# Local attention in blocks of 32 queries by 64 keys, queries projected per job, PSUM given out by the bank, long GpSimd pieces divided

**Profiler page.** How to read it: one execution, slowest core, us unless ns; L and a number is a source line. 1 busy time by engine, 2 the same in 40 slices (tenths; PEclk the granted TensorE clock), 3 DMA queues, 4 the chain that set the end, 5 groups by cost and what they waited for, 6 DMA issues and landing times.

```text
span 1506.2 us, 27710 instructions
## 1 busy us (share of the span) xinstructions
PE 1356.3 (90%) x8416; PEld 1159.2 (77%) x8417; DVE 776.7 (52%) x2185; ACT 466.1 (31%) x904; POOL 558.2 (37%) x381
## 2 busy tenths in 40 slices
PE   6969998898989899868746999999989999999997
PEld 5866888577885789647635888888878888888886
DVE  4553777766788577845762333333323333333332
ACT  2323343334334244255402222222222222222222
POOL 1010330055300741055135622287677663832211
PEclk9999999999999999987857999999999999999999
DMA  7001100030001200240201411114333241121111
GB/s 204 1 29 29 41 2 1 29 98 29 1 29 56 71 1 1 85 98 19 95 28 36 114 29 28 29 22 112 99 111 102 45 113 29 25 32 26 27 15 19
DMA packets 69314, 73.72 MB, mean 49 GB/s; under 512 B 21216, under 2 KB 61536, under 8 KB 69184
## 3 DMA queue, kind: packets, MB, share of 16 engines
q1 hardware_dynamic: 43296, 53.66, 11.5%
q0 software_dynamic: 15680, 18.69, 7.5%
q10 hardware_dynamic: 10224, 0.08, 0.4%
HBM read 48.22 MB, written 18.30 MB: 44 GB/s over the span
## 4 chain that ended last, share of the span: by engine, by line
PE 66%; DVE 11%; POOL 7%; issue 5%; ACT 3%; DMA 2%; POOLq 2%; DVEq 0%; SPq 0%; ACTq 0%
PE ps L738 40%; PE ps L1176 3%; POOL expert_lists L661 3%; PE ps L978 3%; PE ps L847 2%; PE ps L811 2%; PE ps L812 2%; POOL WS L675 2%; PE ps L815 2%; PE ps L800 1%; PE ps L898 1%; PE ps L961 1%; PE ps L1153 1%; PE ps L1010 1%; POOL tb L617 1%
## 5 line engine op out<-in xcount | busy, mean ns | idle before, releaser
L738 PE MATMUL ps<-WS,XTh 128*128 x1136 | 390.0, 404 | 10.4 <-POOL WS L679 9.1
L2039 DVE TENSOR_TENSOR HB<-SA,ps 128x512 f32<-128x512 f32 x142 | 97.7, 688 | 398.6 <-ACT SA L1414 398.6
L738 PEld LDWEIGHTS ps<-WS,XTh 128*128 128x128 f32 x1136 | 215.6, 190 | 57.5 <-issue 11.9
L738 PE MATMUL ps<-WS,HTh 128*128 x1136 | 237.2, 292 | 1.3 <-POOL WS L679 1.0
L738 PE MATMUL ps<-WS,XTl 128*128 x568 | 225.8, 397 | 0.0
L1414 ACT ACTIVATE SA<-ps 128x512 f32<-128x512 f32 x142 | 84.9, 598 | 433.6 <-PE ps L738 433.6
L702 POOL DMA_INDIRECT out_tokens<-YB,YI x71 | 113.3, 1595 | 203.8 <-DVE YB L2049 155.0
L738 PEld LDWEIGHTS ps<-WS,HTh 128*128 128x128 f32 x1136 | 184.3, 189 | 1.7 <-issue 1.7
L661 POOL DMA_INDIRECT expert_lists<-ent,posi x64 | 61.6, 963 | 272.9 <-DVE posi L1875 254.9
L738 PE MATMUL ps<-WS,HTl 128*128 x568 | 159.5, 281 | 0.0
L738 PEld LDWEIGHTS ps<-WS,XTl 128*128 128x128 f32 x568 | 108.3, 191 | 18.8
(11 more groups left out here) (312 smaller groups left out, 2526.9 us busy)
## 6 DMA issues: line engine op xcount, KB each, us to landing
raw<-in_W SPq DMA_DIRECT2D x16, 1024.0 KB, 7.4
raw<-in_V SPq DMA_DIRECT2D x8, 1024.0 KB, 8.2
Vw<-loT SPq DMA_DIRECT2D x8, 640.0 KB, 5.9
xin<-in_x SPq DMA_DIRECT2D x4, 1024.0 KB, 5.0
xb<-in_xtok SPq DMA_DIRECT2D x4, 1024.0 KB, 6.9
out_tokens<-tb SPq DMA_DIRECT2D x3, 1024.0 KB, 4.5
normed_rows<-Vw SPq DMA_DIRECT2D x3, 1024.0 KB, 7.0
EN<-expert_lists ACTq DMA_DIRECT2D x71, 1.0 KB, 1.7
```

Source lines behind the costliest of these rows:

```text
L738: mm = pe.matmul(to, left[l], right[r], start=(k == 0 and n == 0), stop=(k == last and n == 2))
L2039: dve.tensor_tensor(HB[:, h, :], SA[:, h, :], psums[h][:, 512:1024], ALU.mult).then_inc(hb_done, 1)
```

**Starting point.**

- median of 3 runs: 1513.96 us (1508.86 to 1513.98)
- profiled execution: 1508.0 us, span 1506.2 us
- PE busy: 1356.3 us, 90% of the span
- PEld busy: 1159.2 us, 77%
- DVE busy: 776.7 us, 52%
- POOL busy: 558.2 us, 37%
- ACT busy: 466.1 us, 31%
- mean granted clock of PE: 0.96

**Computes.**

```python
q = _heads(_lin(x, lq_w, lq_b)); k = _heads(_lin(x, lk_w, lk_b)); v = _heads(_lin(x, lv_w, lv_b))   # 8 heads of 32
scores = jnp.einsum('bhqd,bhkd->bhqk', q, k) * SCALE
mask = jnp.abs(pos[None, :] - pos[:, None]) > WIN // 2        # WIN = 32: 16 keys to each side
scores = jnp.where(mask[None, None], -jnp.inf, scores)
aw = jax.nn.softmax(scores, axis=-1)
local = _merge(jnp.einsum('bhqk,bhkd->bhqd', aw, v))
```

**Patch.** A local job becomes 128 queries, as four blocks of 32 queries against 64 keys. Four heads share a product (QM block-diagonal on 128 partitions), so that a job is eight products of 64 columns and gives 512 scores a partition; there are 8 jobs a batch, in a ring of 3. The queries are projected job by job (Q0 to Q7) and not in two projections ahead, and are moved into QM by two calls of DVE and four of ACT on 32 partitions each. Four transposes turn a job; the values are weighed in eight products on 64 partitions each. Batch 3 takes the same route as the others. PSUM is given out bank by bank: jobs of one bank (Q, L, LT, O and others) take one, the others a pair. POOL's additions over a whole batch (`xb`, `tb`) are cut in two, and its 16 scatters of a batch's entries in four groups of four, which the weave sets apart. The four strings of the weave are written anew, and the loads of the value windows are six in place of four.

```diff
-QB = 64
+QB = 32
 KB = QB + 2 * HALF
-NB = N // QB
-PAIRS = H // 2
+BLKS = P // QB
+ROWG = CC * BLKS
+RING = 3
...
-    steps = [["s1"], ["k0"], ["k1"], ["q0"], ["q1"], ["w0"], ["w1"], ["t1"], ["ax"], ["L0", "L1"], ["sm"], ["L2", "L3"]]
-    for i in range(NB):
-        steps += [[f"LT{i}"]] + [[name] for name in extra.get(i, [])] + ([[f"L{i + 4}"]] if i + 4 < NB else [])
-        if i % 2:
-            steps.append([f"LP{i // 2}"])
-    return steps
+    steps = [["s1"], ["k0"], ["k1"], ["w0"], ["w1"], ["t1"], ["ax"], ["Q0"], ["L0"], ["sm"], ["Q1"], ["L1"], ["Q2"], ["L2"]]
+    for j in range(NT):
+        steps += [[f"LT{j}"]] + [[name] for name in extra.get(j, [])]
+        steps += [[f"Q{j + 3}"]] if j + 3 < NT else []
+        steps += [[f"LP{j - 1}"]] if j else []
+        steps += [[f"L{j + 3}"]] if j + 3 < NT else []
+    return steps + [[f"LP{NT - 1}"]]
...
+ONE_BANK = ("gm", "gv", "O", "Q", "L", "LT", "vm", "a2t", "gl")
+
+
+def width(name):
+
+    return 1 if name.rstrip("0123456789") in ONE_BANK else 2
...
-                self.slots[s, b, name] = len(group) % SLOTS + (0 if s == "f" else SLOTS)
-                self.before[s, b, name] = group[-SLOTS] if len(group) >= SLOTS else None
-                group.append((s, b, name))
+                n, at = width(name), taken_at[group]
+                k = min(range(0, 2 * SLOTS, n), key=lambda k: (max(at[k:k + n]), -at[k ^ 1]))
+                self.slots[s, b, name] = k + (0 if group == "f" else 2 * SLOTS)
+                self.before[s, b, name] = sorted({x for x in holder[group][k:k + n] if x})
+                for bank in range(k, k + n):
+                    holder[group][bank], at[bank] = (s, b, name), len(self.slots)
...
                 def sub(i):
-                    k = i % 4
-                    if b == B - 1:
-                        return
-                    pool.wait_ge(lmax_ready, b * NB + (i + 1))
-                    pool.tensor_tensor(Ls[:, k], Ls[:, k], lmx[:, k].unsqueeze(2).to_broadcast([P, PAIRS, KB]), ALU.subtract).then_inc(lsub_ready, 1)
+                    k = i % RING
+                    pool.wait_ge(lmax_ready, b * NT + (i + 1))
+                    pool.tensor_tensor(Ls[:, k], Ls[:, k], lmx[:, k].unsqueeze(2).to_broadcast([P, ROWG, KB]), ALU.subtract).then_inc(lsub_ready, 1)
 
                 def norm(i):
-                    k = i % 4
-                    pool.wait_ge(lrec_ready, b * NB + (i + 1))
-                    pool.tensor_tensor(Ls[:, k], Ls[:, k], lrc[:, k].unsqueeze(2).to_broadcast([P, PAIRS, KB]), ALU.mult).then_inc(lp_ready, 1)
-
-                for _ in range(7):
+                    k = i % RING
+                    pool.wait_ge(lrec_ready, b * NT + (i + 1))
+                    pool.tensor_tensor(Ls[:, k], Ls[:, k], lrc[:, k].unsqueeze(2).to_broadcast([P, ROWG, KB]), ALU.mult).then_inc(lp_ready, 1)
...
-                pool.tensor_tensor(tb[:, :, 0:C], xb[:, :, :], outb[:, :].unsqueeze(1).to_broadcast([P, NT, C]), ALU.add).then_inc(tb_biased, 1)
+                pool.tensor_tensor(tb[:, 0:NT // 2, 0:C], xb[:, 0:NT // 2, :], outb[:, :].unsqueeze(1).to_broadcast([P, NT // 2, C]), ALU.add).then_inc(tb_biased, 1)
+                yield
+                pool.tensor_tensor(tb[:, NT // 2:NT, 0:C], xb[:, NT // 2:NT, :], outb[:, :].unsqueeze(1).to_broadcast([P, NT // 2, C]), ALU.add).then_inc(tb_biased, 1)
...
-                    yield
+                        if t % 2:
+                            yield
...
+            pool.memset(shared2[:, 0:2 * CC * BLKS * P], 0.0).then_inc(qm_cleared, 1)
...
-                def local_scores(i):
-                    ps = job(f"L{i}")
-                    if i == 0:
-                        now("A", "q1")
-                    for r in range(PAIRS):
-                        lo = QB * (r % 2)
-
-                        to = 512 * (r % 2) + KB * (r // 2)
-                        mm = pe.matmul(ps[:, to:to + KB], QM[lo:lo + QB, r // 2, i].rearrange("p s q -> p (s q)"),
-                                       kT[lo:lo + QB, r // 2, QB * i:QB * i + KB], start=True, stop=True)
+                def queries(j):
+
+                    ps = job(f"Q{j}")
+                    for c in range(CC):
+                        for k in range(CC):
+                            mm = pe.matmul(ps[:, P * c:P * (c + 1)], lqT[:, k, c * P:(c + 1) * P], xnT[:, k, HALF + P * j:HALF + P * (j + 1)],
+                                           start=(k == 0), stop=(k == CC - 1))
+                    mm.then_inc(mix_done, 1)
+
+                def local_scores(j):
+                    ps = job(f"L{j}")
+                    now("A", f"Q{j}")
+                    now("D", f"Q{j}")
+                    if j == 0:
+                        now("A", "k1")
+                    for c in range(CC):
+                        for g in range(BLKS):
+                            at = P * j + QB * g
+                            to = KB * (BLKS * c + 2 * (g % 2) + g // 2)
+                            mm = pe.matmul(ps[:, to:to + KB], QM[:, j % 2, g, c].rearrange("p s q -> p (s q)"), kT[:, c, at:at + KB], start=True, stop=True)
                     mm.then_inc(mix_done, 1)
...
+                def turn_probs(j):
+                    ps = job(f"LT{j}")
+                    pe.wait_ge(lp_ready, b * NT + (j + 1))
+                    for r in range(2 * CC):
+                        mm = pe.transpose(ps[:, P * r:P * (r + 1)], Ls[:, j % RING, 2 * r:2 * r + 2, :].rearrange("p g j -> p (g j)"), ident[:, :])
+                    mm.then_inc(mix_done, 1)
+
+                def weigh_values(j):
+                    ps = job(f"LP{j}")
+                    now("A", f"LT{j}")
+                    if j == 0:
+                        pe.wait_ge(windows_loaded, (b + 1) * 96)
+                    for c in range(CC):
+                        for g in (0, 2, 1, 3):
+                            rows = slice(KB * (g // 2), KB * (g // 2 + 1))
+                            to = P * (CC * g + c)
+                            mm = pe.matmul(ps[:, to:to + P], Vw[rows, 2 * j + g % 2, c * P:(c + 1) * P], LTs[rows, j % 2, 2 * c + g % 2, :], start=True, stop=True)
+                    mm.then_inc(mix_done, 1)
+
+                queries(0)
+                yield
                 local_scores(0)
-                local_scores(1)
...
-                    ps = take(f"q{c}")
-                    for s in range(2):
-                        ins = act.activation(QM[:, c, :, s, :], ps[:, :].rearrange("p (k q) -> p k q", k=NB), ACT.Identity,
-                                             bias=cols[:, LQM0 + s, c:c + 1], scale=slot2[:, s:s + 1])
-                    ins.then_inc(drained, 1)
...
-                    if b < B - 1:
-                        act.wait_ge(lsub_ready, b * NB + (i + 1))
-                        act.activation(Ls[:, k], Ls[:, k], ACT.Exp).then_inc(lexp_ready, 1)
-                    else:
-                        act.wait_ge(lmax_ready, b * NB + (i + 1))
-                        for r in range(PAIRS):
-                            ins = act.activation(Ls[:, k, r, :], Ls[:, k, r, :], ACT.Exp, bias=lmx[:, k, r:r + 1], accum_out=lsm[:, k, r:r + 1])
-                        ins.then_inc(lexp_ready, 1)
-
+                    k = i % RING
+                    act.wait_ge(lsub_ready, b * NT + (i + 1))
+                    act.activation(Ls[:, k], Ls[:, k], ACT.Exp, scale=SC1).then_inc(lexp_ready, 1)
+
+                def queries(j):
+                    ps = take(f"Q{j}")
+                    if b == 0 and j == 0:
+                        act.wait_ge(qm_cleared, 1)
+                    for s in (2, 3):
+                        for c in range(CC):
+                            ins = act.activation(QM[head_rows(s), j % 2, :, c, s, :], ps[head_rows(s), P * c:P * (c + 1)].rearrange("p (g q) -> p g q", q=QB),
+                                                 ACT.Identity, bias=cols[head_rows(s), LQB, c:c + 1])
+                    ins.then_inc(drained, 1)
...
+                def queries(j):
+                    ps = take(f"Q{j}")
+                    if b == 0 and j == 0:
+                        dve.wait_ge(qm_cleared, 1)
+                    for s in (0, 1):
+                        ins = dve.tensor_tensor(QM[head_rows(s), j % 2, :, :, s, :], ps[head_rows(s), 0:CC * P].rearrange("p (c g q) -> p g c q", c=CC, q=QB),
+                                                cols[head_rows(s), LQB, :].unsqueeze(1).unsqueeze(3).to_broadcast([HD, BLKS, CC, QB]), ALU.add)
+                    ins.then_inc(drained, 1)
+
                 def local_max(i):
-                    k = i % 4
-                    m = 0 if i == 0 else 2 if i == NB - 1 else 1
+                    k = i % RING
+                    m = 0 if i == 0 else 2 if i == NT - 1 else 1
                     ps = take(f"L{i}")
-                    dve.tensor_tensor(Ls[:, k].rearrange("p (c s) j -> p c s j", c=CC),
```

(145 more changed lines are left out.)

127 lines of the change are left out of this document (55 added, 72 removed).

**Estimate beforehand.** The prediction took PE to bound the kernel while batches 0 to 2 are mixed. From 1514 us it took 18 us for those batches and 9 us for batch 3, giving 1487 us, with a range of 1464 to 1509 us.

**Outcome.** The edit saved 1.2% of the run time.

The changed kernel takes 1494.39 us (median of 4 runs, 1492.67 to 1495.88) against 1513.97 us (1508.86 to 1514.72): the ratio is 0.9881, 95% interval 0.9864 to 0.9898, 1.2% faster. The profiled executions have spans of 1492.7 and 1506.2 us, 13.5 us apart, where the medians are 19.6 us apart: the profiled execution of before (1508.0 us) was 6.0 us under its median, that of the changed kernel (1494.5 us) was at its median. What follows explains the 13.5 us of the span.

What follows compares the result with a forecast made beforehand.

Steps and rivals of the forecast that it cites:

- PE's own work decides in batches 0 to 2: Batches 0 to 2: PE, busy 145.3 of 160 us, bounds the kernel; its smaller local products save 3 us a batch.
- the 18 us expected there: Batches 0 to 2: 3 us a batch from PE's products and another 3 from less idling, over three batches about 18 us.
- The local products fall from 43.9 to 40.7 us a batch: PE's values, scores, transposes and queries per batch: 12.8, 14.7, 5.0 and 8.2 us after, from 16.3, 10.6, 9.9 and 7.1.
- Banks freed sooner and smaller pieces for DVE, POOL and ACT close some 9 us of idle time: Batches 0 to 2: fewer local elements and earlier free banks close another 3 of 14.7 us of PE idling per 160.
- Batch 3 gains 9 us: Batch 3: divided POOL pieces remove most of PE's 8.6 us wait at the turn; POOL's returning subtraction counts against it; 9 us.
- The experts don't move: The experts' part of the kernel: no change in time expected.
- The way to be slower: Local jobs: scores lose overlap, query moves lengthen the chain to the norm; some 4 us a batch, 1530 us; slower: 0.08.

**Why the prediction's time came out and its reasons only in part.**

The forecast was 1487 us, with a range of 1464 to 1509; measured were 1494.4 us, 19.6 us under the kernel before. The main cause of the gain is that PSUM is given out bank by bank and that POOL's long pieces are divided. With these two taken back, and the new blocks kept, the kernel took 1515.7 us, a ratio of 1.002 to the kernel before (0.9999 to 1.0041), where the whole change has 0.9881. Taken back one at a time, pairs of banks cost 5.0 us and whole pieces 9.4 us by the ratios. On the old blocks the two parts alone reached 0.9926, 11 of 18 us. What the new blocks bring on top, 6.8 us by the ratios, is largely the bank, as far as the runs show: a scores job of 64 queries by 96 keys needed two banks, one of blocks of 32 by 64 fits one. With the scores job alone spread over two banks again, at the same cost of its products, the kernel took 1498.2 us, 5.1 us more by the ratios. The 5 us of the banks are near the noise: the intervals of these ratios (0.9895 to 0.9933 with pairs, 0.9888 to 0.9943 with the scores in two banks) just reach that of the changed kernel (0.9864 to 0.9898). The new blocks bring nothing without the two other parts, and these bring 11 of the 18 us without the blocks, so neither half explains the whole. The new weave was not tried apart from the blocks.

Step by step:

- **PE's own work decides in batches 0 to 2, so that 3 us less of it a batch are 3 us gained.** This step failed. It was read from PE being busy 145.3 of 160 us, and stood for 9 of the 18 us expected there. With scores products that read half of the partitions, against the same kernel at full height, 18.7 us of PE's work left these batches and the stretch became 9.8 us shorter: this work returned about half of its price. And the new blocks without the two other parts took 4.8 us of PE's work away, gave 4.6 us of idle time and returned nothing (524.3 to 524.1 us). The 15.2 us that the change gained there go with other things: putting the scores job's second bank back costs 7.0 us of them in its trace, and undivided pieces of POOL 7.6 us (516.7 for 509.1). The forecast counted the divided pieces in batch 3 alone and put nothing for them here.
- **The local products fall from 43.9 to 40.7 us a batch.** At a clock of 0.98 they came to 37.9 us (scores 15.3, values 9.0, queries 8.6, transposes 4.9). The values were mis-sized: 100 ns a record were put for 64 partitions in alternating halves, and they took 71. The scores were near (14.7 for 15.3). But over three batches PE's busy time fell by 7.3 us, not by the 18 that 6 us a batch would give. A part of that is the clock: in 130 to 300 us it was 0.93, where before it was 0.99, and the scores took 18.4 us there and the queries 10.0. All seven kernels with the new blocks were granted 0.94 to 0.96 in these batches, the two with the old ones 0.98. The forecast had no term for this, and no run filled PE's gaps there, so its cost stays open.
- **Banks freed sooner and smaller pieces for DVE, POOL and ACT close some 9 us of idle time.** 7.9 us were closed, from 51.8 to 43.9. The size was near, but not for the reason given: with the new blocks' smaller pieces alone PE idled 4.6 us more, so that the banks and the divided pieces of POOL carry 12.5 us of idle time (56.4 to 43.9).
- **Batch 3 gains 9 us.** This step failed, too: it lost 1.3 (143.6 to 144.9 us). The divided pieces and the banks did bring 5.7 us there on the old blocks (143.6 to 137.9). The new blocks took 7.0 us back: their scores cost 24.0 us, at a clock of 0.69 in 640 to 800 us, against 11.9 before, and POOL has its subtraction again. The full height of the scores is the larger part: at half height, with the same banks, the batch was 6.7 us shorter (146.3 to 139.6). The clock is a part of the same cost: with PE's gaps filled by needless products the scores fell to 18.9 us and the batch to 141.2 us, 3.7 us less. The forecast had no term for what the new products cost at the clock of this batch. The share of the subtraction was not measured.
- **The experts don't move.** 736.7 and 737.1 us.
- **The way to be slower**, lost overlap of the scores and a longer chain, was half seen: the overlap was lost (131 ns a record for 83), and the new blocks alone gained nothing (1.002). It did not outweigh the rest.

In the sum, 15.2 us were gained in batches 0 to 2 where 18 were expected, and none where 9 were expected in batch 3. That 1494.4 us lie in the range is in part luck: the 18 us came nearly true in size for other reasons than those given, and the range, 45 us wide, covered the missing 9.

**What to carry to other kernels.**

An engine that is busy 90% of a stretch need not return its work at full price: take a known amount away and see what comes back, here 9.8 of 18.7 us, and change nothing else in that run, since a second bank was enough to make it read 2.8 of 16.4. Where several streams share one in-order engine, give buffers out in the size that a job uses, shape the job to fit one, and cut long pieces of a helping engine at the points where others wait for it; both were worth more here than what the new blocks saved on products. Parts of a change that bring nothing alone may bring much together, so take them back in pairs as well as one by one. In a stage with gaps, price a product at the clock that the stage is granted, and not at that of the full stage next to it.

**What the runs showed of the hardware.**

With 64 columns in both, scores products that read 64 partitions in alternating halves took 69 ns a record (8.77 / 128) and those that read all 128 took 120 ns (15.33 / 128), at a clock of 0.98; values products in alternating halves took 71 ns for 128 columns. So at this size the price went with the height and the alternation, and hardly with the columns. Needless work shortened a stage: with 26 added records the clock of 640 to 700 us was 0.89 and not 0.69, and batch 3 was 3.7 us shorter, in one trace of each. On POOL 16 undivided scatters took 0.96 us each, with 0.30 us between them, 20 us in all. PE's records in one stretch of 10 us with 4.2 us of idle time were followed by 30 us at 0.50.
